# Moving the first two key blocks of a context product from step 0 to steps 1 and 2 of the next head

## The diff under test

In step 0 of a head TensorE does no context work, and the two waits stand ahead of the context part of step 1. Steps 1, 2 and 3 hold key blocks 0 to 2, 3 to 5, and 6 and 7; before, steps 0 to 3 held two each. The other engines' programs are as before.

```diff
 EARLY_CONTEXT = (7, 15)
+LATE_BLOCKS = {1: (0, 1, 2), 2: (3, 4, 5), 3: (6, 7)}
 RDEN_BEFORE = 1
...
             def add_context(n, h, i):
                 if i == 0:
-
+                    return
+                if i == 1:
                     pe.wait_ge(ctx_lo_done, 4 * n + 2 * h + CTX_LO_DONE_CREDIT)
                     pe.wait_ge(pt_lo_done, NCHUNK * n + 12 * h + PT_LO_DONE_CREDIT)
                 if i == 4:
...
                     pe.wait_ge(v_lo_done, 2 * n + h + 1)
                 if i < 4:
-                    context(1 - h, 1, (2 * i, 2 * i + 1))
+                    context(1 - h, 1, LATE_BLOCKS[i])
                 else:
                     context(h, 0, (i - 4,))
```

## The computation

```python
x = x + 0.5 * ffn(layernorm(x), gate_up_proj, down_proj)
x = x + attn(layernorm(x), Wq, Wk, Wv, Wo)
x = x + 0.5 * ffn(layernorm(x), gate_up_proj, down_proj)

def attn(x, Wq, Wk, Wv, Wo):
    q, k, v = (split_heads(x @ W) for W in (Wq, Wk, Wv))
    q, k = rope(q), rope(k)
    scores = einsum('bhqd,bhkd->bhqk', q, k) / sqrt(128)
    attn = softmax(where(causal, -1e30, scores))
    return merge_heads(einsum('bhqk,bhkd->bhqd', attn, v)) @ Wo
```

## Where the time went without the edit

| what | value |
|---|---|
| median of 3 runs | 2207.69 us |
| profiled execution, its own time | 2208.11 us |
| its span in the trace | 2206.3 us |
| granted TensorE clock, mean | 0.981 of full |
| TensorE matmul busy (PE) | 2055.1 us, 93% |
| VectorE busy (DVE) | 1769.6 us, 80% |
| ScalarE busy (ACT) | 1326.5 us, 60% |
| GpSimd busy (POOL) | 1101.0 us, 50% |
| TensorE waits for pt_lo ahead of the context product, 200 to 2000 us | 20.6 us, 30 times |
| TensorE waits for pt_lo ahead of a score product, 200 to 2000 us | 36.3 us, 32 times |

### Its profile

The page is one execution under the profiler, slowest core; times in us unless marked ns, Lnnn a source line. Parts: engine busy times, 40 slices in busy tenths (PEclk is TensorE's granted clock), DMA queues, the critical chain, the costliest instruction groups (busy, mean ns, idle before and its releaser), DMA issues. The chain is left out here.

```text
span 2206.3 us, 49472 instructions
## 1 busy us (share of the span) xinstructions
PE 2055.1 (93%) x14448; PEld 1907.7 (86%) x14448; DVE 1769.6 (80%) x4804; ACT 1326.5 (60%) x3239; POOL 1101.0 (50%) x1080
## 2 busy tenths in 40 slices
PE   6859999999999999999999999999999999999868
PEld 6848888988889898888988899898889988898768
DVE  7867888888878888888878888888888888888666
ACT  5725666666656666666656666666666666666544
POOL 4435555455445555555445445555555455445133
PEclk9979999999999999999999999999999999999979
DMA  5562111111213111111212111111221111111054
GB/s 186 193 222 73 41 43 40 43 48 35 80 50 87 48 46 45 40 43 38 84 44 74 48 48 48 48 47 44 80 75 47 44 48 35 41 48 48 10 187 149
DMA packets 107735, 148.41 MB, mean 67 GB/s; under 512 B 10752, under 2 KB 71936, under 8 KB 106752
## 3 DMA queue, kind: packets, MB, share of 16 engines
q1 hardware_dynamic: 104768, 136.88, 21.9%
q10 hardware_dynamic: 2880, 10.49, 1.4%
HBM read 76.02 MB, written 20.97 MB: 44 GB/s over the span
## 5 line engine op out<-in xcount | busy, mean ns | idle before, releaser
L1033 ACT ACTIVATE probs<-ps_s,neg_max 128x512 f32<-128x512 f32 (+3 forms) x768 | 442.5, 585 | 336.9 <-DVE neg_max L1153 336.8
L965 POOL TENSOR_TENSOR qk_lo<-qk_raw,qk_hi 128x512 fp32r<-128x512 f32 x256 | 327.1, 1290 | 509.9 <-ACT qk_hi L1017 509.9
L1040 ACT ACTIVATE pt_hi<-ps_s 128x512 fp32r<-128x512 f32 (+3 forms) x768 | 348.1, 490 | 299.4 <-PE ps_s L1315 299.2
L1160 DVE TENSOR_TENSOR pt_lo<-ps_s,pt_hi 128x512 fp32r<-128x512 f32 (+3 forms) x768 | 403.0, 553 | 146.4 <-ACT pt_hi L1040 140.1
L1315 PE MATMUL ps_s<-idn,probs 128*128 128x128 f32 x2304 | 338.8, 274 | 3.3 <-ACT probs L1033 3.0
L1147 DVE TENSOR_REDUCE part_max<-ps_s 128x1 f32<-128x512 f32 (+3 forms) x640 | 333.9, 522 | 0.1
L1307 PE MATMUL ps_s<-qk_hi 128*128 128x512 f32 (+3 forms) x768 | 287.3, 374 | 39.4 <-DVE pt_lo L1160 38.4
L1326 PE MATMUL ps_c<-pt_hi,v_hi 128*128 128x512 f32 (+3 forms) x776 | 272.5, 351 | 23.7 <-DVE pt_lo L1160 23.7
L1315 PEld LDWEIGHTS ps_s<-idn,probs 128*128 128x128 f32 x2304 | 266.3, 140 | 18.0 <-ACT probs L1033 5.1
L1326 PE MATMUL ps_c<-pt_lo,v_hi 128*128 128x512 f32 (+3 forms) x776 | 269.0, 347 | 0.0
L1326 PE MATMUL ps_c<-pt_hi,v_lo 128*128 128x512 f32 (+3 forms) x776 | 268.8, 346 | 0.0
(11 more groups left out here) (120 smaller groups left out, 5736.3 us busy)
## 6 DMA issues: line engine op xcount, KB each, us to landing
qk_raw<-rot SPq DMA_DIRECT2D x256, 128.0 KB, 2.3
qk_raw<-qk_raw SPq DMA_DIRECT2D x128, 128.0 KB, 2.2
raw_q<-in_L_attn_Wq_dram SPq DMA_DIRECT2D x34, 256.0 KB, 2.5
raw_k<-in_L_attn_Wk_dram SPq DMA_DIRECT2D x34, 256.0 KB, 2.5
raw_v<-in_L_attn_Wv_dram SPq DMA_DIRECT2D x33, 256.0 KB, 2.6
raw_o<-in_L_attn_Wo_dram SPq DMA_DIRECT2D x32, 256.0 KB, 2.7
x<-x SPq DMA_DIRECT2D x16, 512.0 KB, 3.8
ffn_x_in<-in_L_attn_x_dram ACTq DMA_DIRECT2D x10, 512.0 KB, 4.5
```

The costliest lines, as they stand in the source:

```text
L965: pool.tensor_tensor(qk_lo[:, kind, h, toks], qk_raw[:, kind, h, toks], f(qk_hi[:, kind, h, toks]), ALU.subtract).then_inc(qk_lo_done, 1)
L1033: act.activation(probs[:, s % 2, CH * c:CH * c + k], ps_s[:, score_bank(ci), 0:k], ACT.Exp, bias=neg_max[:, s % 4:s % 4 + 1], accum_out=de ...
L1040: act.activation(pt_hi[i // 4][:, 4 * c:4 * c + k // P, P * (i % 4):P * (i % 4) + P], ps_s[:, score_bank(ci), 0:k].rearrange("p (j q) -> p ...
L1160: dve.tensor_tensor(pt_lo[i // 4][:, at[0], at[1]], ps_s[:, score_bank(ci), 0:k].rearrange("p (j q) -> p j q", q=P), f(pt_hi[i // 4][:, at ...
```

## Measured

Run time went up by 2.2%.

The changed kernel takes 2256.11 us, median of 4 runs (2254.71 to 2259.87), against 2207.45 us before: a ratio of 1.0225, 95% interval 1.0207 to 1.0243, or 48.7 us more. That is 1.52 us for each of the 32 pairs of heads.

A forecast was written before the change was run, and what follows sets the result against it. TensorE was taken to bound the attention stage, so only its idle time counts; about 1.3 us lost in each of 32 pairs made 42 us, so 2250 us, with 8 chances in 10 for 2222 to 2260 us.

The forecast's parts named there:

- Second head, 1.1 us lost a pass: Step 9's output product waits 1.84 us for w_lo_o, starts only 0.3 us earlier, with 1.39 us of context still behind it.
- First head, 0.2 us lost a pass: Ahead of step 1's turning, TensorE arrives earlier and waits about 0.2 us for the exponential, which ends at 1019.41.
- the sentence that TensorE has work queued without a wait through the steps behind: In the steps behind the new waits, TensorE never idles, so nothing gives the lost time back: about 1.3 us a pair.
- The sum: Both heads' losses together: about 1.3 us for each of 32 pairs, 42 us, so 2250 us.
- The other side: Weights truly there by 1045.6: step 8's 0.65 us wait goes without a new one, 2193 us; faster by over 0.2%: 0.08.

The follow-up runs named there:

- The kernel with a wait of 0.92 us at the same place: Changed kernel with GpSimd making w_lo_o, the low part of the output weights, ahead of step 7's rotations of q instead of behind them: 2213.22 us, ratio 1.0027.

## Afterwards

### Why the prediction was right in its sum and wrong in two of its terms

In this kernel TensorE works through a pair of heads in 16 steps, steps 0 to 7 for the first head and 8 to 15 for the second; each step turns (transposes) its tile's probabilities and carries parts of a context product and of fills for other products. The change leaves steps 0 and 8 without context work.

The forecast was 2250 us, slower, with a range of 2222 to 2260 us; 2256.11 us were measured. The main cause was forecast and is shown: without context work in the second head's first step, TensorE reaches the output product of the next step before GpSimd has made the low part of the output weights, and waits 1.95 us there in a typical pass. With that part made earlier in GpSimd's queue, ahead of one rotation, the changed kernel took 2213.22 us, and made a whole step earlier 2175.03 us, while neither edit moved the kernel before the change (2206.65 and 2207.32 us). With the blocks moved in the second head alone the kernel took 2253.92 us, practically the whole loss.

Point by point:

- **Second head, 1.1 us lost a pass.** Right in kind, somewhat small. The way from the turning of step 7 to that of step 10 went from 11.33 to 12.59 us, 1.26 us. The forecast let the output product start at the very end of GpSimd's row; in the trace it starts 0.13 us behind it (1007.85 to 1007.98). Behind the wait its first product also holds the second back by 0.21 us (1007.98 to 1008.19), where it was 0.12 us (1047.76 to 1047.88). In the last pass of a batch the old wait was 1.03 and not 0.65 us, and the loss is 0.87 us. 28 passes of 1.26 us and three of 0.87 us make 38 us. In the last pair of all, which has no fills for a next pair, the same way became shorter, from 12.13 to 10.93 us.
- **First head, 0.2 us lost a pass.** Wrong. The wait for the exponential came, and the turning of step 2 was 0.32 us later, but that of step 3 was not late any more. The step that failed is the sentence that TensorE has work queued without a wait through the steps behind, so that nothing gives it back. In step 3 it did wait, 0.28 us, for VectorE to empty a bank for the k fill, and that wait took up the delay. With the blocks moved in the first head alone the kernel took 2205.79 us, ratio 0.9995, so the term is zero within the noise, and 32 times 0.2 us, about 6 of the 42 us, fall away.
- **The clock.** Missing from the forecast. In 7 of the 31 passes in which the trace shows the wait for the weights, TensorE ran at half clock behind it (granted clock 0.50 to 0.61 over 3 us, close to the 1.2 GHz level), and the way to the turning of step 9 took 4.42 to 4.46 us instead of 2.88: 7 times 1.56 us are 11 us. The kernel with a wait of 0.92 us at the same place has no such pass. Between batches, where TensorE waits up to 2.2 us for `pt_lo`, the kernel before has one such stretch (0.55 from 653 to 656 us) and the changed one two (0.57 from 666 to 669, 0.56 from 1161 to 1164 us). The Trainium skill, "TensorE: Matmul & The Clock Gate", section "HAM oscillation — how this bites in real kernels", tells of a loop whose wait, some 3 to 5 us for a DMA, brings the array back to the low clock in every pass, so that the cost of warming up is paid each time. This trace agrees on what happens and differs on how often, with a shorter wait: about one pass in four.
- **The sum.** Over the 31 passes 38 us of waiting and 11 us of clock are 49 us. In the two traces the way from step 7's turning in the first pass to that in the last one grew by 49.6 us (1857.52 to 1907.15), while 0.4 us came back ahead of it and 2.6 us behind it, 1.20 of them in the last pair. So the spans of the two traces differ by 46.6 us; the medians differ by 48.7 us. The forecast's 42 us came near because errors cancel in part, which was luck: the first head's 6 us were not there, the second head's loss was 3 us too small, and the clock's 11 us were left out.
- **The other side.** The strongest way to a faster kernel was that the weights are there in time, which would give 2193 us. They were not. When they were made to be, the kernel took 2175.03 us, so the mechanism held and its size was too small: the wait in front of the context product was priced at 0.45 us a pair, below the 0.65 us that its row names, and its removal gave 0.92 us. By the starts, the old context product began 0.92 us behind the single turning of step 8 (1044.82 to 1045.74), which needs 0.03 us when the next product is ready (1005.23 to 1005.26 in the changed kernel).

What holds GpSimd's low part back is its queue, not its work: the high part was ready at 1005.47, and the low part started at 1006.57, behind the rotation of q. The Trainium skill, "TensorE: Matmul & The Clock Gate", section "Architectural detail: the array is 16× 32×32, not 1× 128×128", calls ScalarE's and VectorE's queues strictly first in, first out, and GpSimd's so for each of its cores; the trace agrees, as work that was ready stood for 1.1 us behind other work.

Not tried: why the clock falls in some passes and not in others with the same wait. That the longer wait brings the half clock rests on the comparison with the kernel whose wait is 0.92 us; the length of the wait was varied in no other way.

### What to carry to other kernels

Before work is moved away from a place, look at what the next instruction of that queue needs and when it is ready: work in front of it may be hiding a producer that is just in time. Here an input was ready 0.3 us ahead of its reader, so that moving 1.39 us of work away exposed it; making the input earlier turned a loss of 49 us into a gain of 31 us. A delay on the critical engine costs only up to the next wait that it can eat, so follow it from start to start over some steps before it is multiplied by the number of passes.

### What the runs showed of the hardware

- Behind a TensorE wait of 1.94 to 1.95 us the granted clock fell to about half (0.50 to 0.61 over 3 us) in 7 of 31 passes, which cost about 1.56 us each; in the kernel with the blocks moved in the second head alone, whose wait is the same, it was again 7 of 31. With 0.92 us at the same place it fell in none.
- A wait costs TensorE more than its idle column says, as that counts from the modelled end of the product ahead: 0.65 us of idle time in the row were worth 0.92 us, the row with 0.92 us stands for 1.16 us (11.57 against 10.41 us from turning to turning), and the row with 1.95 us for 2.18 us (12.59 against 10.41 us).
